# One PSUM bank for all products at a step's end, in a decoder layer with routed experts

## What was changed

What a step makes at its end (values of `c3`, router sums of `c5`, positions, the early counts, the turned keys) goes to column ranges of one bank, as one use `end` with one signal, `end_ready`. Each part has its own semaphore for being taken, and TensorE waits for all those of a step where it writes the next use but one. The two halves of a state share one use and one signal. In mixed steps the router's sums move behind the values and are taken at the start of the next step; choosing, counting and placing of three half batches move one step later, so there are 52 steps, and `EARLY` goes from 20 to 21.

```diff
-    {... (2, 0): 37, (2, 1): 40, (3, 0): 45, (3, 1): 49},      # CHOOSE
+    {... (2, 0): 37, (2, 1): 41, (3, 0): 46, (3, 1): 50},
...
-    {... (2, 0): 38, (2, 1): 41, (3, 0): 46, (3, 1): 50})      # PLACED
+    {... (2, 0): 38, (2, 1): 42, (3, 0): 47, (3, 1): 51})
-SENT = [list(range(23, 31)), [31, 32, 33, 34, 35, 35, 36, 36], list(range(40, 48)), [48, 48, 49, 49]]
+SENT = [list(range(23, 31)), [31, 32, 33, 34, 35, 35, 36, 36], list(range(40, 48)), [49, 49, 50, 50]]
-EARLY = 20
+EARLY = 21
...
         if state_built(s) is not None:
-            for c in range(CC):
-                use(sm, "st", state_built(s), c)
+            use(sm, "st", state_built(s))
...
+            def small_emptied(key):
+                if key[0] != "end":
+                    pe.wait_ge(sm_free, SM_COUNT[key])
+                    return
+                s = key[1]
+                if chain_tile(s, 3) is not None:
+                    pe.wait_ge(values_taken, chain_tile(s, 3) + 1)
+                if chain_tile(s, 5) is not None:
+                    pe.wait_ge(rt_taken, chain_tile(s, 5) + 1)
+                for b, half in at_step(PLACED, s):
+                    pe.wait_ge(pos_taken, HALVES * b + half + 1)
+                if s == COUNT_STEP:
+                    pe.wait_ge(early_taken, 1)
+                if keys_turned(s) is not None:
+                    pe.wait_ge(kt_taken, CC * (keys_turned(s) + 1))
+
             def small_into(key):
-                pe.wait_ge(sm_free, SM[key] - 1)
+                if SM[key] >= 2:
+                    small_emptied(SM_ORDER[SM[key] - 2])
                 return sm_bank(key)
...
+            def end_products(s):
+                if not ends(s):
+                    return
+                small_into(("end", s))
+                c3, c5, keys = chain_tile(s, 3), chain_tile(s, 5), keys_turned(s)
+                if c3 is not None:
+                    ins = context_values(c3)
+                if c5 is not None:
+                    ins = route(c5)
                 for b, half in at_step(PLACED, s):
                     pe.wait_ge(counted_ready, HALVES * b + half + 1)
-                    dst = small_into(("pos", b, half))[:, 0:EXP * HT]
-                    pe.matmul(dst, before[:, :], counted[:, :, 1:HT + 1], start=True, stop=False)
-                    pe.matmul(dst, ones[:, :], cum[:, :, 0:HT], start=False, stop=True).then_inc(sm_ready, 1)
+                    pe.matmul(place_sums(b, half), before[:, :], counted[:, :, 1:HT + 1], start=True, stop=False)
+                    ins = pe.matmul(place_sums(b, half), ones[:, :], cum[:, :, 0:HT], start=False, stop=True)
+                if s == COUNT_STEP:
+                    pe.wait_ge(counted_ready, HALVES * EARLY_BATCHES)
+                    ins = pe.matmul(early_total, ones[:, :], counted[:, :, 0], start=True, stop=True)
+                if keys is not None:
+                    pe.wait_ge(ctx_loaded, 16 * (keys + 1))
+                    for c in range(CC):
+                        ins = pe.transpose(turned_keys(keys, c), ctx_sb[:, c * P:(c + 1) * P], ident[0:KEYS, 0:KEYS])
+                ins.then_inc(end_ready, 1)
...
-                if c3 is not None:
-                    context_values(c3)
-                if c5 is not None:
-                    route(c5)
+                end_products(s)
                 last = state_built(s)
...
                     for c in range(CC):
-                        dst = small_into(("st", last, c))
+                        if c == 0:
+                            small_into(("st", last))
+                        dst = state_sums(last, c)
...
-                        ins.then_inc(sm_ready, 1)
-                positions(s)
...
+                    ins.then_inc(sm_ready, 1)
...
                 if i >= LAG:
                     down_products(i + 1 - LAG)
-                if c5 is not None:
-                    route(c5)
...
-                if c3 is not None:
-                    context_values(c3)
+                end_products(s)
                 up_products(i + 3)
                 down_products(i + 3 - LAG)
-                positions(s)
```

More of the change, by code:

```diff
@@ L131, in home_before @@
     return max((u // TB for u in range(g) if home(u) == home(g)), default=None)
+ROUTE0 = XH * (XD + 1)
+PLACE0 = ROUTE0 + EXP
+COUNTS0 = PLACE0 + EXP * HT
+KEYS0 = COUNTS0 + EXP
+assert KEYS0 + CC * KEYS <= 512
 KEY_GROUPS = [(0, 1), (1, 2), (2, 4), (4, 6), (6, 8)]
@@ L155, in at_step, with keys_turned, value_step, route_step_of @@
     return [key for key in table if table[key] == s]
+def keys_turned(s):
+    b, i = divmod(s - TB - 2, TB + 1)
+    return b if i == 0 and 0 <= b < B else None
+def value_step(g):
+    return g + g // TB + TB + 5
+def route_step_of(g):
+    return g + g // TB + TB + 7
+def ends(s):
+    return (chain_tile(s, 3) is not None or chain_tile(s, 5) is not None or at_step(PLACED, s)
+            or s == COUNT_STEP or keys_turned(s) is not None)
 def record_sends(s):
@@ L204, in bank_uses @@
             use(sm, "nm", split_piece(s))
-        if s >= MIX0 and c5 is not None:
-            use(sm, "rt", c5)
         if c3 is not None:
@@ L213, in bank_uses @@
             use(big, "lg", c2)
-        if c3 is not None:
-            use(sm, "pv", c3)
+        if ends(s):
+            use(sm, "end", s)
         if s < MIX0 and c5 is not None:
             use(tr, "x2", c5)
-            use(sm, "rt", c5)
         if state_built(s) is not None:
-            for c in range(CC):
-                use(sm, "st", state_built(s), c)
[L222 to L229, removed]
+            use(sm, "st", state_built(s))
     use(sm, "cnt")
@@ L234 @@
 TR, SM, BIG = bank_uses()
+SM_ORDER = list(SM)
+END_COUNT = {key[1]: n + 1 for n, key in enumerate(key for key in SM_ORDER if key[0] == "end")}
+SM_COUNT = {key: n + 1 for n, key in enumerate(key for key in SM_ORDER if key[0] != "end")}
 BIG_ORDER = list(BIG)
@@ L482, in layer @@
         sm_ready, sm_free = sem("sm_ready"), sem("sm_free")
+        end_ready, values_taken, kt_taken = sem("end_ready"), sem("values_taken"), sem("kt_taken")
+        st_step = sem("st_step")
+        rt_taken, pos_taken, early_taken = sem("rt_taken"), sem("pos_taken"), sem("early_taken")
         big_ready, qkv_taken = sem("big_ready"), sem("qkv_taken")
@@ L517, in big_bank, with value_sums, route_sums, place_sums @@
             return big[BIG_PLACE[key]]
+        def value_sums(g):
+            return sm_bank(("end", value_step(g)))[:, 0:XH * (XD + 1)]
+        def route_sums(g):
+            return sm_bank(("end", route_step_of(g)))[:, ROUTE0:ROUTE0 + EXP]
+        def place_sums(b, half):
+            return sm_bank(("end", PLACED[b, half]))[:, PLACE0:PLACE0 + EXP * HT]
+        def turned_keys(b, c):
+            return sm_bank(("end", (TB + 1) * b + TB + 2))[:, KEYS0 + c * KEYS:KEYS0 + (c + 1) * KEYS]
+        def state_sums(b, c):
+            return sm_bank(("st", b))[:, c * (P + 1):(c + 1) * (P + 1)]
+        early_total = sm_bank(("end", COUNT_STEP))[:, COUNTS0:COUNTS0 + EXP]
         def staging(n):
@@ L601, in load_residual @@
                 if g >= 2:
-                    sp.wait_ge(sm_free, SM["wo", g - 2] + 1)
+                    sp.wait_ge(sm_free, SM_COUNT["wo", g - 2])
                 sp.dma_start(XRES[:, g % 2, :], x_in[g]).then_inc(xres_loaded[g % 2], 16)
@@ L606, in load_context @@
                 if b >= 1:
-                    sp.wait_ge(sm_ready, SM["kt", b - 1, CC - 1] + 1)
+                    sp.wait_ge(end_ready, END_COUNT[(TB + 1) * (b - 1) + TB + 2])
                     sp.wait_ge(mask_ready, b)
@@ L615, in load_values @@
                 else:
-                    sp.wait_ge(sm_ready, SM["pv", TB * b - 1] + 1)
+                    sp.wait_ge(end_ready, END_COUNT[value_step(TB * b - 1)])
                 for c, p, h, key, n in SEGMENTS:
@@ L795, in residual_bias @@
                 if g == 0:
-                    pool.wait_ge(sm_free, SM["cv", CC - 1] + 1)
+                    pool.wait_ge(sm_free, SM_COUNT["cv", CC - 1])
                 pool.tensor_tensor(XRES[:, g % 2, :], XRES[:, g % 2, :], cvec[:, :], ALU.add).then_inc(xc_ready, 1)
@@ L817, in gather @@
                 if t == 0:
-                    pool.wait_ge(sm_ready, SM["st", B - 1, CC - 1] + 1)
+                    pool.wait_ge(sm_ready, SM_COUNT["st", B - 1])
                     for i in range(2):
@@ L911, in copy_probs @@
                 if g >= 1:
-                    act.wait_ge(sm_ready, SM["pv", g - 1] + 1)
+                    act.wait_ge(end_ready, END_COUNT[value_step(g - 1)])
                 act.activation(pT[0:rows_, at:at + n, :], tr_bank((kind, g))[0:rows_, 0:n, :], ACT.Copy).then_inc(tr_copied, 1)
@@ L979, in _ @@
                     if home_before(a) is not None:
-                        act.wait_ge(sm_ready, SM["st", home_before(a), CC - 1] + 1)
+                        act.wait_ge(sm_ready, SM_COUNT["st", home_before(a)])
                     src = big_bank(("qkv", a))
@@ L1050, in small_wait @@
```

(79 more changed lines are left out.)

## The program it belongs to

```python
q = softmax(split(x @ Wq.T + bq), axis=-1)       # 16 heads of 16
k = softmax(split(x @ Wk.T + bk), axis=-2)       # over the 1024 tokens
state = einsum('bhnd,bhne->bhde', k, v)
out = layernorm(merge(einsum('bhnd,bhde->bhne', q, state))) * ln_g + ln_b
x1 = layernorm(x + out @ Wo.T + bo)
w = softmax(einsum('bhqd,bhkd->bhqk', Q(x1) / sqrt(32), K(ctx)) + xb + mask)   # 8 heads, 77 keys
x2 = layernorm(x1 + einsum('bhqk,bhkd->bhqd', w, V(ctx)))
p, idx = top_k(softmax(x2 @ router_w), 4); p = p / p.sum()
y = sum_over_4(p * (gelu(x2 @ up_w[idx]) @ down_w[idx]))      # 256 -> 1024 -> 256
return layernorm(x2 + y)
```

## Where the time went without the edit

| | before |
|---|---|
| median of 3 runs (lowest to highest) | 1261.03 us (1260.08 to 1261.4) |
| profiled execution, its own time | 1258.35 us |
| its span | 1256.6 us |
| mean granted TensorE clock | 0.932 |
| PE, PEld busy | 1081.1 us (86%), 910.0 us (72%) |
| DVE, ACT, POOL busy | 741.5 us (59%), 528.1 us (42%), 642.0 us (51%) |

### Profiler output for the unedited kernel

The page is one execution under the profiler, slowest core; times in us unless marked ns, Lnnn a source line. Parts: engine busy times, 40 slices in busy tenths (PEclk is TensorE's granted clock), DMA queues, the critical chain, the costliest instruction groups (busy, mean ns, idle before and its releaser), DMA issues.

```text
span 1256.6 us, 27281 instructions
## 1 busy us (share of the span) xinstructions
PE 1081.1 (86%) x8576; PEld 910.0 (72%) x8576; DVE 741.5 (59%) x1813; ACT 528.1 (42%) x1148; POOL 642.0 (51%) x739
## 2 busy tenths in 40 slices
PE   6658887797865889989989999999999999999960
PEld 3346665575654778778878888888888888888750
DVE  2578878876984667566674444444444444444326
ACT  2766556553542355454423333333333333333214
POOL 3013322655766557676786655555555555554324
PEclk9789889887877899899999999999999999999985
DMA  5453222112111333233345644456554444553436
GB/s 142 147 161 104 79 76 78 50 31 84 38 59 34 79 57 69 56 66 73 49 80 71 91 77 77 77 77 77 77 78 77 77 77 77 77 77 61 65 47 250
DMA packets 159970, 100.63 MB, mean 80 GB/s; under 512 B 106957, under 2 KB 151169, under 8 KB 159841
## 3 DMA queue, kind: packets, MB, share of 16 engines
q1 hardware_dynamic: 129824, 63.21, 20.5%
q0 software_dynamic: 30016, 35.68, 19.4%
HBM read 49.55 MB, written 31.59 MB: 65 GB/s over the span
## 4 chain that ended last, share of the span: by engine, by line
PE 66%; DVE 14%; ACT 7%; issue 4%; DMA 4%; POOL 3%; SPq 1%; DVEq 0%; ACTq 0%; POOLq 0%
PE big L1730 28%; PE big L1749 14%; PE trans L1749 11%; PE big L1767 2%; POOL slot_records L813 2%; PE big L1673 2%; DMA w_down<-in_L_ffn_down_w_dram 1%; PE trans L1592 1%; ACT pr L954 1%; PE small L1684 1%; PE small L1652 1%; DVE w_down L1088 1%; DVE stat L1092 1%; DVE xm L1391 1%; PE trans L1662 1%
## 5 line engine op out<-in xcount | busy, mean ns | idle before, releaser
L1730 PE MATMUL big<-xgT,w_up 128*128 128x256 f16 (+1 forms) x3456 | 412.1, 269 | 10.6 <-ACT h L938 5.8
L938 ACT ACTIVATE h<-big,up_scale 128x512 f32<-128x512 f32 x270 | 185.5, 687 | 440.1 <-PE big L1730 434.9
L1730 PEld LDWEIGHTS big<-xgT,w_up 128*128 x3456 | 326.8, 99 | 55.5 <-issue 14.2
L843 POOL DMA_INDIRECT token_sums<-y,rec x135 | 222.6, 1649 | 249.7 <-ACT y L946 217.7
L1363 DVE TENSOR_SCALAR hh<-h,h_scale 128x512 f16<-128x512 f32 x270 | 132.6, 491 | 347.3 <-ACT h L938 347.0
L1749 PE MATMUL big<-w_down,hh 128*128 x1296 | 221.0, 273 | 0.8 <-DVE hl L1365 0.5
L1365 DVE SCALAR_TENSOR_TENSOR hl<-h,h_scale,hh 128x512 f16<-128x512 f32 x270 | 204.3, 757 | 9.6
L1749 PE MATMUL big<-w_down,hl 128*128 x648 | 176.7, 273 | 0.0
L828 POOL DMA_INDIRECT xg<-token_rows,rec x135 | 137.8, 1021 | 48.8 <-issue 39.3
L789 POOL TENSOR_SCALAR ve<-mv 128x1 f32<-128x1 f32 x96 | 27.1, 282 | 243.9 <-DVE mv L1096 243.4
L813 POOL DMA_INDIRECT slot_records<-recs,posi x128 | 132.4, 1034 | 34.9 <-issue 34.9
(11 more groups left out here) (261 smaller groups left out, 1413.4 us busy)
## 6 DMA issues: line engine op xcount, KB each, us to landing
w_down<-in_L_ffn_up_w_dram SPq DMA_DIRECT2D x8, 1024.0 KB, 5.1
w_down<-in_L_ffn_down_w_dram SPq DMA_DIRECT2D x7, 1024.0 KB, 5.8
wqkv_XA<-in_x_dram SPq DMA_DIRECT2D x32, 128.0 KB, 2.6
XRES<-in_x_dram SPq DMA_DIRECT2D x32, 128.0 KB, 2.3
token_sums<-X SPq DMA_DIRECT2D x32, 128.0 KB, 1.7
token_rows<-XR SPq DMA_DIRECT2D x32, 128.0 KB, 1.7
sums<-token_sums SPq DMA_DIRECT2D x8, 512.0 KB, 6.5
out_dram<-sums SPq DMA_DIRECT2D x8, 512.0 KB, 2.6
```

The lines of the kernel that those rows point to most:

```text
L843: pool.indirect_dma_start(acc[0:EARLY_BATCHES * N, :] if t < EARLY else acc, bass.IndirectOffsetOnAxis(ap=rec[:, t % RING, j, 0:1], axis=0 ...
L938: act.activation(h[:, i % H_RING, :], psu[up_bank(i)], ACT.Gelu_apprx_tanh, scale=k["up_scale"][:, t:t + 1]).then_inc(gelu_ready, 1)
L1730: ins = pe.matmul(psu[up_bank(i)][:, j * size(t):(j + 1) * size(t)], w[:, ws, c, m:m + P], xgT[:, t % 2, xs * CC + c, 0:size(t)], start=(n ...
```

## On the chip

Faster: a run takes 1.5% less time than it did.

| | before | after |
|---|---|---|
| median | 1260.55 us | 1242.12 us |
| ratio to before (95% interval) | | 0.9849 (0.9832 to 0.9866) |
| profiled execution, its own time | 1258.35 us | 1242.11 us |
| its span | 1256.6 us | 1240.4 us |
| mean granted TensorE clock | 0.932 | 0.938 |

The change takes 18.4 us off. Both engines do the same work as before; what is gone is waiting. Measured again in a later comparison, the same changed kernel took 1236.93 us beside 1259.45 us, ratio 0.9832 (0.9812 to 0.9853). In that comparison the ratios leave out slow executions, one of the kernel before (5176.04 us) and two of the kernel with values and router sums split again (1741.31 and 3478.13 us), and the medians, which count them, move by 0.2 us at most without them.

The account below looks back on a forecast made before the run. It took a loop between VectorE and TensorE to bound the first 413 us, expert products on TensorE the rest; 18 us of waits off less 2 us for one more mixed step gave 1245 us, 8 in 10 between 1231 and 1257.

Parts of the forecast that it names:

- A loop between VectorE and TensorE bounds the first 413 us: Steps up to about 413 us: a VectorE-TensorE loop bounds them; TensorE stands still 40.1 us in 13 waits.
- VectorE's waits, 26 us, are the bound, and 18 us of them come off: Before 413 us: VectorE waits 14.9 us for projections, 11.3 for the state; at most 26 go, 18 counted.
- What removes the waits: Step's end: in one bank extra products need no release of their own; the state follows a bank freed within the step.
- Key maxima no longer wait for the router sums: Ahead of key maxima: with one bank for the step's end this wait goes; no size of its own given.
- GpSimd's record sends hold the last steps before 413 us: Last steps before 413 us: GpSimd's record sends hold them, the reason for counting 18 us instead of 26.
- The joint signal delays the values by 0.61 us only where VectorE is already waiting: Step's end: values wait for router sums too, 0.61 us, which matters only where VectorE is already waiting.
- One mixed step more costs 2 us: Mixed steps: router sums taken one step later add a step; its tile's groups only move; 2 us for its single bank.
- The sum of 16 us off: Whole kernel: 18 us of waits removed less 2 us for the extra mixed step.
- the strongest way to the other side: Most of 51 steps: joint signal costs 0.6 us each, removed stalls were hidden; about 1281 us; chance of slower 0.09.

## Review

### Why the prediction was right

The main cause of the gain: in the steps before the mixed ones (a mixed step computes an expert tile too) there were two uses of the two PSUM banks at their end, values and router sums. A third use, for turned keys, state or positions, had to wait for the values or the router sums, which VectorE takes only in its next step; TensorE stood still meanwhile and then made the next projections late, and VectorE waited for those. Joining values and router sums in one use puts a product of the same step two uses back (the heads' output, its projection or a weights' norm), which VectorE releases within the step. Two runs show it. With values and router sums split again before the mixed steps, and everything else left as changed, 3.97 us of idle stood again ahead of turned keys and the kernel took 1257.26 us beside 1236.93 for the change. With the change kept and only TensorE's waits for VectorE put back it took 1264.23 us, slower than before.

The prediction, point by point:

- **A loop between VectorE and TensorE bounds the first 413 us, and TensorE's idle ahead of the extra products lengthens it.** Right in the steps with such products. In one that turns keys the 4.13 us of idle went, VectorE's 3.27 us of wait for the projections went, and from one taking of the heads' output by VectorE to the next (its `Z`) the step fell from 14.34 to 10.26 us.
- **VectorE's waits, 26 us, are the bound, and 18 us of them come off.** In size about right. The first trace has 14.1 us of these waits gone and the first expert tile 14.6 us earlier (401.21 against 415.78 us). In a second trace of the same kernel 15.7 us of them are gone (10.5 left), and that tile came at 392.86 us, 22.9 us earlier. The 18 us lie between. They were set below 26 without being worked out, and two profiles of one kernel differ by 8.4 us there, so that they fit this well is in part luck.
- **What removes the waits.** The prediction named both the bank shared by the extra products and the state that now follows a use released within its step. The joining of values and router sums carries the gain: all the rest, kept without it, took 1257.26 us beside 1259.45 us before, 2.2 of 22.5 us. With the turned keys as a use of their own behind the joined ones the kernel took 1235.90 us, ratio 0.9815, not to be told from the change's 0.9832 in its second comparison, and the steps behind the keys were as long as with the change to 0.01 us. Positions or the state as separate uses behind the joined ones were not tried.
- **Key maxima no longer wait for the router sums.** True, and worth little: 8.69 us of idle ahead of one key maximum became 7.87 us ahead of the heads' output just behind it, still until VectorE took the router sums of the step. It was long because VectorE was working out the slots of the early expert tiles.
- **GpSimd's record sends hold the last steps before 413 us.** Right. The last send began at 395.58 us before and at 382.38 after; the lead there is 13.2 us, as at the first of this series (370.38 and 357.18). From one `Z` to the next the two steps up to 399.52 us (before) had gained 4.9 us, and the step behind them lost 3.2 us of it again. There VectorE no longer waits for the state (3.47 and 1.23 us before), but its next wait, for GpSimd's `rstd`, grew from 4.20 to 10.62 us. So part of the 14.1 us of waits only moved to GpSimd.
- **The joint signal delays the values by 0.61 us only where VectorE is already waiting.** Right: ahead of taking the values VectorE waits for TensorE once in the change's first profile, for 1.0 us, and not at all before.
- **One mixed step more costs 2 us.** This is the term that was mis-sized. From the first activation of expert tile 0 to that of tile 17 the kernel took 255.7 us before, 254.0 and 255.5 us in two traces of the change, and 253.8 us with the old timetable put back into the change. The step moves a tile and adds nothing that these runs resolve; the kernel with the old timetable took 1236.11 us in all, the change 1236.93.

The sum of 16 us off stands against 18.4 us measured, and 22.5 us in the second comparison (1236.93 beside 1259.45); without the 2 us it would have been 18. The loss that was the strongest way to the other side, the joint signal paid in most steps with the removed waits hidden, didn't occur: the waits were not hidden.

### What to carry to other kernels

Where products take turns in n banks, look for each at the use n back in the fixed order and at when its reader comes to it: a wait is cheap if the reader takes it in the same step, and costs a round trip between engines if it takes it in the next. Joining two small products so that the order's distance ends in the same step removes it (3.97 us of idle with values and router sums apart, none with them joined). Sharing the bank with the turned keys as well brought nothing that was measured here. The price is read from the other engine's wait behind the idle, since the idle alone (40.1 us here) counts some that only moves to the next product.

### What the runs showed of the hardware

TensorE's idle cost more than its own length here. Stretches of the timeline, before and then after the change, around the turned keys and the projections behind them (window: its length, busy us of PE, PEld, DVE, ACT, POOL, granted clock, DMA share, GB/s):

```profile
178.30:182.40 4.10, 0.00 (x1) 0.03 (x1) 3.95 (x11) 0.65 (x1) 2.09 (x6) 0.70 0.32 96
182.40:187.80 5.40, 5.40 (x15) 3.25 (x16) 1.81 (x5) 2.49 (x10) 0.79 (x2) 0.59 0.00 0
```

```profile
178.70:181.80 3.10, 3.10 (x15) 1.99 (x14) 3.06 (x8) 3.00 (x11) 2.08 (x6) 1.00 0.39 127
```

Before, the granted clock fell while TensorE idled and was 0.59 of full on average in the stretch after: 0.50, the lower of its two levels (1.2 and 2.4 GHz), from 183.40 to 186.40 us, and back at the upper towards the end. The four products there took 3.51 us. After, without the idle, it was 1.00 and they took 1.88 us. The Trainium skill says in "TensorE: Matmul & The Clock Gate", section "What's actually happening", that the clock is halved or let through whole by how busy the engine has been; the trace agrees, with 0.50 there behind the idle and 1.00 without it. The price is not fixed: with values and router sums split again, the same four products took 2.77 us behind 3.97 us of idle.

Executions of one kernel differ with no change at all (on which chip the first of these two profiles was taken is not on record): VectorE took the changed kernel's first heads' output at 89.00 and 86.95 us in two profiles, and its first expert activation came at 401.21 and 392.86 us. Part of it is TensorE's clock: from 97 to 104 us the granted clock was 0.58 in the first of the two and 1.00 in the second, and four such products took 3.42 and 1.88 us there. How much of the 8.4 us that is was not tried.
